# Pooled attention stages of a ViT layer: four couple-wide loops in place of seven pair-wide ones

### Which function is being tuned?

```python
def _mlp(x, W, b, g, be):
    return jax.nn.gelu(_ln(x @ W + b, g, be), approximate=False)
...
k = elu(heads(x @ Wk)) + 1        # q the same way, v without elu
kc, vc = (k, v)
for i in range(3):                # 36 -> 18 -> 9 -> 5 tokens an image
    kc = pair_mean(kc)            # padded to even length
    kc = _mlp(kc, pool_W[i], pool_b[i], pool_g[i], pool_be[i])
    vc = pair_mean(vc)
kc = kc / math.sqrt(kc.shape[2])
kv = einsum('bhnd,bhne->bhde', kc, vc)
out = einsum('bhnd,bhde->bhne', q, kv) / (sum(q * kc.sum(2)) + 1e-06)
for i in reversed(range(3)):
    out = _mlp(out, exp_W[i], exp_b[i], exp_g[i], exp_be[i])
...                               # output projection, residual, then a
...                               # mixture of 8 experts and a shared one
```

### What was edited?

The pooled stages work on couples of pairs, 768 columns to a VectorE or ScalarE instruction where it was 384, with two buffers (`ksq`, `kg`, `kz`) where there were three. The first stage's maps run inside the keys' loop, two couples behind. The Gelu loops of stages 0 and 1 each also hold the next stage's maps; the third Gelu loop stands alone. Keys and queries are projected couple by couple into bank pairs, and these loops are unrolled. Ln and Exp come in parts, so that the Gelu loop of the first columns need not wait for the last. The pooled values are projected inside the first joined loop. The preparation of the maps' weights is spread over the first four steps of the keys' loop, and the load of `wbd` is issued by GpSimd at the start and no longer by SyncE behind the patches.

```diff
+F_CHUNK, F_CHUNKS, F_BANK = (CHUNK, CHUNK // 2, K3 // 2), (3, 3, 2), (0, 2, 2)
+G_CHUNK, G_CHUNKS = (CHUNK, K2 // 2, K3), (3, 2, 1)
+R_FIRST, E_FIRST = (0, 3, 5, 6), (0, 2, 4, 5)
...
+        def ksq_act(act, i, m):
+            P, n, at = ks[i], F_CHUNK[i], F_BANK[i]
+            act.wait_ge(P.y_ps, 4 * (m + 1))
+            if m >= 2:
+                act.wait_ge(P.sums, 2 * (m - 1))
+            act.activation(ksq[:, m % 2, :, 0:n], psum[:, at:at + 2, 0:n], ACT.Square, bias=bias_of(i)).then_inc(P.y_sq, 1)
...
+        def kz_dve(dve, i, q):
+            c, j = divmod(q, COUPLES)
+            P, n = ks[i], G_CHUNK[i]
+            dve.wait_ge(P.rb_ps, q + 1)
+            if q >= 2:
+                dve.wait_ge(P.g_out, q - 1)
+            dve.tensor_tensor(kz[:, q % 2, :, 0:n], KBUF[i][:, 2 * j:2 * j + 2, c * n:c * n + n], psum[:, 4:6, 0:n],
+                              ALU.mult).then_inc(P.z_out, 1)
...
-            sp.wait_ge(consts_set, N_CONST)
-            for a in range(2):
-                sp.dma_start(wbd[64 * a:64 * a + 64, :, 64 * a:64 * a + 64], dram["maps"]).then_inc(wbd_in, 16)
...
+            for a in range(2):
+                pool.dma_start(wbd[64 * a:64 * a + 64, :, 64 * a:64 * a + 64], dram["maps"]).then_inc(wbd_in, 16)
...
+            for t in range(2, ALL):
+                pe.wait_ge(k_f[3], t - 1)
+                project(wk, k_f[0], 4 + 2 * (t % 2), t)
+                pooled_keys(t - 2)
+                if t >= 3:
+                    pooled_sums(t - 3)
...
+            for i in range(STAGES - 1):
+                count = G_CHUNKS[i] * COUPLES
+                if i:
+                    kb_pe(pe, i, 0)
+                kb_pe(pe, i, 1)
+                for q in range(count):
+                    if q + 2 < count:
+                        kb_pe(pe, i, q + 2)
+                    pe.wait_ge(ks[i].next_out, (i + 1) * (q + 1))
+                    kf_pe(pe, i + 1, q)
+                    if q:
+                        ks_pe(pe, i + 1, q - 1)
+                    if i == 0 and q < PAIRS:
+                        pooled_values(q)
+                ks_pe(pe, i + 1, count - 1)
+            for q in range(COUPLES):
+                kb_pe(pe, 2, q)
...
+                for q in range(count - 2):
+                    kg_act(act, i, q + 2)
+                    ksq_act(act, i + 1, q)
+                    if i == 0 and q < PAIRS:
+                        values_copy(q)
...
+            for t in range(ALL + 1):
+                if t < ALL:
+                    finish_map(k_f, kg[:, t % 2, :, :], 4 + 2 * (t % 2), t)
+                if t:
+                    pool_couple(t - 1)
+                if t >= 3:
+                    pooled_y(t - 3)
+                if t >= 4:
+                    pooled_var(t - 4)
+                prepare(t)
+                if t in (7, 10):
+                    dve.wait_ge(x1T_ready, TILES + 2)
+                    pooled_rows(t // 3 - 2)
```

More of the change, by code:

```diff
@@ L151, in build @@
         sq = view(arena_b, PAIRS * K3 + 2 * IMAGES * POOLED + 6 * CHUNK, [PAIRS, GROUP])
+        ring = PAIRS * K3 + 2 * IMAGES * POOLED
+        ksq = view(arena_b, ring, [2, 2, CHUNK])
+        kg = view(arena_b, ring + 4 * CHUNK, [2, 2, CHUNK])
+        kz = view(arena_b, ring + 8 * CHUNK, [2, 2, CHUNK])
         zb2 = view(arena_b, 0, [2, 2, CHUNK])
@@ L313, in shift_of @@
             return vecs[:, 12 + s:13 + s]
[L317 to L327, removed]
-                for a in range(2):
[L329 to L369, removed]
+        def r_part(act, n, first, last, var_out, count):
+            act.wait_ge(var_out, count)
+            cols = slice(first, last)
+            act.activation(var[:, cols], var[:, cols], ACT.Ln, bias=eps[:, :]).then_inc(r_log, 1)
+            act.wait_ge(r_log, n + 1)
+            act.activation(rstd[:, cols], var[:, cols], ACT.Exp, scale=-0.5, bias=rscale[:, :]).then_inc(r_exp, 1)
@@ L371, in split_dve, with r_cols @@
+        def r_cols(dve, n, parts, first, last):
+            dve.wait_ge(r_exp, parts)
+            dve.tensor_scalar(r_main[:, 0:last - first], rstd[:, first:last], 1.0, None, ALU.mult).then_inc(rchain, 1)
+            dve.wait_ge(rchain, n + 1)
+            dve.scalar_tensor_tensor(out=rsplit[:, first:last], in0=r_main[:, 0:last - first], scalar=rest_rows[:, 0:1],
+                                     in1=rstd[:, first:last], op0=ALU.mult, op1=ALU.subtract).then_inc(r_ready, 1)
         def split_dve(dve, src, dst, length, chain, n):
@@ L382, in split_dve @@
                                      ALU.subtract)
[L384 to L417, removed]
+        KBUF = (kp1, kp2, kc3)
@@ new lines, in sum_bank, with kf_pe @@
+        def sum_bank(i, c):
+            return 2 + c % 2 if i == 0 else 6 + c % 2 if i == 1 else 7 - c % 2
+        def kf_pe(pe, i, m):
+            c, j = divmod(m, COUPLES)
+            P, p, n, at = ks[i], 2 * j, F_CHUNK[i], F_BANK[i]
+            if m:
+                pe.wait_ge(P.y_out, m)
+            cols = slice(c * n, c * n + n)
+            if i < 2:
+                for h in range(2):
+                    for a in range(2):
+                        rows = slice(64 * a, 64 * a + 64)
+                        pe.matmul(bank[at + a][64 * h:64 * h + 64, 0:n], wbd[rows, i, 64 * a:64 * a + 64],
+                                  KBUF[i][rows, p + h, cols], start=True, stop=True).then_inc(P.y_ps, 1)
+            else:
+                for h in range(2):
+                    pe.matmul(bank[at + h][:, 0:n], wbd[:, i, :], KBUF[i][:, p + h, cols],
+                              start=True, stop=True).then_inc(P.y_ps, 2)
@@ new lines, in ks_pe @@
+        def ks_pe(pe, i, m):
+            c, j = divmod(m, COUPLES)
+            P, n = ks[i], F_CHUNK[i]
+            pe.wait_ge(P.y_sq, m + 1)
+            if j == 0 and c >= 2:
+                pe.wait_ge(P.var_out, c - 1)
+            for h in range(2):
+                p = 2 * j + h
+                rows = slice(32 * (p % 4), 32 * (p % 4) + 32)
+                pe.matmul(bank[sum_bank(i, c)][rows, 0:n], ind[:, p // 4, :], ksq[:, m % 2, h, 0:n],
+                          start=(p < 4), stop=(p + 4 >= PAIRS)).then_inc(P.sums, 1)
@@ new lines, in ksq_act, with ky_dve @@
+        def ksq_act(act, i, m):
[4 more added lines that the diff above has]
+            act.activation(ksq[:, m % 2, :, 0:n], psum[:, at:at + 2, 0:n], ACT.Square, bias=bias_of(i)).then_inc(P.y_sq, 1)
+        def ky_dve(dve, i, m):
+            c, j = divmod(m, COUPLES)
+            P, n, at = ks[i], F_CHUNK[i], F_BANK[i]
+            dve.wait_ge(P.y_sq, m + 1)
+            dve.tensor_scalar(KBUF[i][:, 2 * j:2 * j + 2, c * n:c * n + n], psum[:, at:at + 2, 0:n], bias_of(i), None,
+                              ALU.add).then_inc(P.y_out, 1)
@@ new lines, in kvar_dve, with kb_pe @@
+        def kvar_dve(dve, i, c):
+            P, n = ks[i], F_CHUNK[i]
+            dve.wait_ge(P.sums, 2 * COUPLES * (c + 1))
+            dve.tensor_copy(var[:, c * n:c * n + n], bank[sum_bank(i, c)][:, 0:n]).then_inc(P.var_out, 1)
+        def kb_pe(pe, i, q):
+            c, j = divmod(q, COUPLES)
+            P, n = ks[i], G_CHUNK[i]
+            if j == 0:
+                pe.wait_ge(r_ready, R_FIRST[i] + c + 1)
+            if q:
+                pe.wait_ge(P.z_out, q)
+            for h in range(2):
+                mm = pe.matmul(bank[4 + h][:, 0:n], sel[:, 2 * j + h, :], rsplit[:, c * n:c * n + n],
+                               start=True, stop=True)
+            mm.then_inc(P.rb_ps, 1)
@@ new lines, in kz_dve, with kg_act @@
+        def kz_dve(dve, i, q):
+            c, j = divmod(q, COUPLES)
+            P, n = ks[i], G_CHUNK[i]
+            dve.wait_ge(P.rb_ps, q + 1)
[3 more added lines that the diff above has]
+                              ALU.mult).then_inc(P.z_out, 1)
+        def kg_act(act, i, q):
+            c, j = divmod(q, COUPLES)
+            P, n = ks[i], G_CHUNK[i]
+            act.wait_ge(P.z_out, q + 1)
+            if i < 2 and q >= 2:
+                act.wait_ge(P.next_out, (i + 1) * (q - 1))
+            dst = kg[:, q % 2, :, 0:n] if i < 2 else kc3[:, 2 * j:2 * j + 2, :]
+            act.activation(dst, kz[:, q % 2, :, 0:n], ACT.Gelu, bias=shift_of(i), scale=gain_of(i)).then_inc(P.g_out, 1)
@@ new lines, in kpool_dve @@
+        def kpool_dve(dve, i, q):
+            c, j = divmod(q, COUPLES)
+            P, n = ks[i], G_CHUNK[i]
+            dve.wait_ge(P.g_out, q + 1)
+            if i == 0:
+                dve.tensor_tensor(kp2[:, 2 * j:2 * j + 2, c * (n // 2):(c + 1) * (n // 2)], kg[:, q % 2, :, 0:n:2],
+                                  kg[:, q % 2, :, 1:n:2], ALU.add).then_inc(P.next_out, 1)
+            else:
+                rows = kg[:, q % 2, :, 0:n].rearrange("p h (i r) -> p h i r", r=9)
+                dst = kc3[:, 2 * j:2 * j + 2, c * (K3 // 2):(c + 1) * (K3 // 2)].rearrange("p h (i r) -> p h i r", r=POOLED)
+                dve.tensor_tensor(dst[:, :, :, 0:4], rows[:, :, :, 0:8:2], rows[:, :, :, 1:8:2],
```

(270 more changed lines are left out.)

100 lines of the change are left out of this document (11 added, 89 removed).

### What did one profiled run look like?

How to read it: one execution, slowest core, us unless ns; L and a number is a source line. 1 busy time by engine, 2 the same in 40 slices (tenths; PEclk the granted TensorE clock), 3 DMA queues, 4 the chain that set the end, 5 groups by cost and what they waited for, 6 DMA issues and landing times.

```text
span 1030.4 us, 21485 instructions
## 1 busy us (share of the span) xinstructions
PE 826.6 (80%) x5562; PEld 525.4 (51%) x5563; DVE 753.6 (73%) x1712; ACT 468.6 (45%) x888; POOL 426.2 (41%) x537
## 2 busy tenths in 40 slices
PE   6899674349978886576868873899989999999995
PEld 5765121015567776211117772566656666666653
DVE  4579757763466767696876767889868888888884
ACT  2334464444422222466774452455545455555542
POOL 6068888888122228887000020671022232233232
PEclk9999895668999998698898965899999999999998
DMA  6444444444010002444400087113032122222211
GB/s 200 144 141 127 128 133 135 130 132 124 0 54 0 0 0 90 130 128 133 202 1 1 1 343 293 59 67 69 16 116 35 31 34 35 31 31 36 32 27 16
DMA packets 65524, 87.71 MB, mean 85 GB/s; under 512 B 13600, under 2 KB 51824, under 8 KB 64336
## 3 DMA queue, kind: packets, MB, share of 16 engines
q1 hardware_dynamic: 54816, 69.96, 21.4%
q0 software_dynamic: 9504, 14.73, 6.7%
q10 hardware_dynamic: 1168, 2.58, 1.0%
HBM read 53.74 MB, written 33.51 MB: 85 GB/s over the span
## 4 chain that ended last, share of the span: by engine, by line
PE 56%; DVE 24%; ACT 7%; issue 7%; DMA 4%; DVEq 1%; POOL 0%; SPq 0%; ACTq 0%; POOLq 0%
PE psum L1124 19%; PE psum L1143 9%; PE psum L1133 4%; DMA arena<-in_patches 3%; PE psum L1011 3%; PE psum L974 3%; DVE arena_b L490 3%; PE psum L860 2%; ACT arena_b L1248 2%; DVE arena L1565 2%; PE psum L1068 2%; PE psum L447 2%; DVE arena_b L1662 2%; PE psum L341 2%; PE psum L458 1%
## 5 line engine op out<-in xcount | busy, mean ns | idle before, releaser
L1124 PE MATMUL psum<-arena,xT 128*128 (+1 forms) x930 | 234.3, 383 | 11.6 <-issue 6.5
L845 POOL DMA_INDIRECT out<-orow,dest x44 | 79.4, 1804 | 189.3 <-DVE orow L1799 178.2
L1374 ACT ACTIVATE arena_b<-psum 128x256 f32<-128x256 f32 x186 | 71.5, 384 | 182.7 <-PE psum L1124 158.5
L1785 DVE SCALAR_TENSOR_TENSOR arena_b<-arena_b 128x256 f16<-128x256 f32 x372 | 141.1, 421 | 14.2
L1124 PEld LDWEIGHTS psum<-arena,xT 128*128 128x128 f16 x930 | 86.7, 99 | 82.6 <-issue 16.0
L1143 PE MATMUL psum<-arena,hidT 128*128 (+1 forms) x1116 | 127.6, 247 | 1.0 <-ACT hidT L1379 1.0
L1379 ACT ACTIVATE hidT<-psum 128x512 f16<-128x512 f16 x186 | 110.6, 595 | 10.2 <-PE psum L1133 9.4
L774 POOL TENSOR_TENSOR hidT<-stage,scale 128x512 f16<-128x512 f32 (+1 forms) x81 | 79.6, 982 | 67.0 <-DMA stage<-in_w 63.8
L1778 DVE TENSOR_SCALAR arena_b<-psum 128x256 f32<-128x256 f32 x186 | 78.8, 424 | 30.6 <-ACT arena_b L1374 28.1
L887 PE MATMUL psum<-arena 97*128 (+3 forms) x288 | 96.7, 497 | 1.9 <-DVE arena_b L409 1.4
L1143 PEld LDWEIGHTS psum<-arena,hidT 128*128 128x128 f16 x1116 | 90.3, 98 | 6.2 <-issue 1.3
(11 more groups left out here) (231 smaller groups left out, 1387.0 us busy)
## 6 DMA issues: line engine op xcount, KB each, us to landing
stage<-in_w SPq DMA_DIRECT2D x54, 256.0 KB, 2.9
arena<-parts SPq DMA_DIRECT2D x8, 1536.0 KB, 12.4
arena<-in_patches SPq DMA_DIRECT2D x18, 384.0 KB, 3.0
parts<-hidT SPq DMA_DIRECT2D x54, 128.0 KB, 2.4
parts<-stage SPq DMA_DIRECT2D x54, 128.0 KB, 2.5
stage<-in_w SPq DMA_DIRECT2D x27, 192.0 KB, 2.4
arena<-parts SPq DMA_DIRECT2D x8, 576.0 KB, 32.6
xrow<-slots SPq DMA_DIRECT2D x44, 96.0 KB, 1.9
```

The lines of the kernel that those rows point to most:

```text
L845: pool.indirect_dma_start(out[:, :], bass.IndirectOffsetOnAxis(dest[:, m, 0:1], 0), orow[:, m % 2, :], None, compute_op=ALU.add).then_inc( ...
L1124: mm = pe.matmul(bank[u][:, :], xT16[:, b, k, :], w13_all[:, ds(e * 2 * W13 + w * W13 + h * 2 * HIDDEN + u * 512, 512)], start=(k, h, w) = ...
L1785: dve.scalar_tensor_tensor(out=dst, in0=sgate[:, u, :], scalar=SILU_LIMIT, in1=sup[:, u, :], op0=ALU.min, op1=ALU.mult).then_inc(hid_parts, 1)
```

### How long did it take before?

| what | value |
|---|---|
| median of 3 runs | 1026.19 us (1024.0 to 1029.43) |
| the profiled execution, own time | 1032.22 us |
| its span in the profile | 1030.4 us |
| busy TensorE / VectorE / ScalarE / GpSimd | 826.6 / 753.6 / 468.6 / 426.2 us |
| mean granted TensorE clock | 0.906 |
| keys' loop | 64 to 116 us |
| pooled stages | 116 to 234 us |
| queries' loop | 234 to 285 us |

### What happened to the run time?

The edit cost 1.8% of the run time.

| | before | after |
|---|---|---|
| median | 1025.15 us (1024.0 to 1029.43, 4 runs) | 1044.0 us (1041.94 to 1045.3, 4 runs) |
| after to before | | 1.0179, 95% interval 1.0141 to 1.0216 |
| the profiled execution, own time | 1032.22 us | 1045.3 us |
| its span | 1030.4 us | 1043.3 us |
| mean granted TensorE clock | 0.906 | 0.877 |

A forecast was written before the change was run, and what follows sets the result against it. The compute chain would end about 34 us earlier (9, 16 and some 9), near 251, but GpSimd's first blocks at 261.3 bound the core's start, so 23 us counts: 1026.2 less 23 is 1003 us, range 996 to 1013.

The forecast's parts named there:

- The keys' loop with the first maps is bound by TensorE and takes about 69 us: Keys' loop joined with the first maps: TensorE-bound, about 69 us instead of 78.5, so 9 us less.
- The first joined loop takes 32 us instead of 48.5: First Gelu loop joined with the second maps, couple-wide: estimated 32 us instead of 48.5, so 16 us less.
- The second Gelu loop and the third maps save some 9 us: Second Gelu loop, VectorE's (23.11 of 26.00 us), joined by the third maps: some 9 us less with its tail.
- The queries keep their length: Queries' loop, with the keys' matmuls: TensorE's own, and it keeps its length.
- Of the gain only 23 us can reach the core: Attention core's start: of 34 us gained, only 23 reaches it, as GpSimd's first blocks stay at 261.3.
- The rival named as the strongest: Before the core: denser VectorE stream holds GpSimd up, core near 301, time 1042 us; slower in all given 0.05.
- the rival's quarter: GpSimd's operations until 254 us: each a quarter longer under the denser VectorE stream, putting the core near 301.

### Why was the prediction wrong?

The main cause of the slower time is an order on VectorE, not an amount of work. In the keys' loop the bias of the first stage's couple stands behind the clamp and pair sum of the newest keys' couple; TensorE's next maps need that bias, and the clamp needs a projection that TensorE has only just finished. With the bias moved ahead, and nothing else changed, the kernel took 1015.47 us instead of 1044.0, which is also faster than before the change (0.99, 0.9859 to 0.9942). The Trainium skill, PSUM — Partial Sum Buffer, "Engine vs sequencer instructions", says that VectorE's queue is strictly first in, first out. The trace agrees: VectorE stood idle 8.01 us ahead of a clamp whose Exp was not done, with a bias behind it that, for the last 5.3 us of them, needed nothing more.

The points of the prediction, one by one:

- **The keys' loop with the first maps is bound by TensorE and takes about 69 us: wrong.** It took 93.8 us, where the two loops had taken 78.5. This is the step that failed: engine totals (45.12 and 19.89 us of TensorE, about 55 of VectorE) were added as if the loop overlapped them, and who waits for whom within a step was not followed. In the kernel after the change TensorE's maps waited 20.5 us for the bias of the couple before, and the granted clock in the stretch was 0.80. With the bias first the loop took 69.2 us at 0.94; the figure fits the loop when its order lets the engines overlap. The Trainium skill, TensorE: Matmul & The Clock Gate, "What's actually happening", says that the clock is halved unless activity keeps it up. The rows agree: behind the four waits of 3.60 to 4.14 us that a projection follows, a couple's projection took 3.24 to 5.49 us for 2.85.
- **The first joined loop takes 32 us instead of 48.5: wrong.** It took 56.6. Here too the bias stood behind a product that needs TensorE's newest broadcast; TensorE waited 1.67 us in each step of 6.44 and ran at a granted clock of 0.54. With the bias ahead of the product the loop took 42.7 us, so some 11 us of the miss were not order but my sum: VectorE's 31.7 us were taken for the whole. What the sum left out, the latency between engines at both ends of the loop and the matmuls at half clock, is argued from the rows and was not tried apart.
- **The second Gelu loop and the third maps save some 9 us: right.** 34.3 us for 42.8, 8.5 less; with the bias first 30.1.
- **The queries keep their length: right.** 50.1 us for 51.2.
- **Of the gain only 23 us can reach the core, as GpSimd's first blocks come at 261.3: the mechanism right, but not reached by this change.** After the change they were ready at 261.9 and the core began at 300.7. With both biases first and the values projected ahead of the first joined loop the core did wait for them: blocks at 265.8, first matmul at 265.93, the time 1009.73 us. The limit lay 4.5 us later than I put it, since the splitting ended at 259.2 instead of 254.4.
- **The rival named as the strongest, GpSimd held up by the denser VectorE stream, 1042 us: the time came close, the cause was another.** GpSimd ended its splitting at 255.3 us, 0.9 later, and so nothing of the 15.8 us by which the core began later is GpSimd's doing; that the time fell near 1042 is luck. A small effect of the kind may exist: in the faster kernel with the bias first in the keys' loop the splitting ended at 262.7 us, 8.3 later than before; from 64 us on GpSimd was busy 166.5 us for 161.5, where the rival's quarter would have been 40. What makes it later was not tried.

The stages show 15.8 us of the 18.9 (core at 300.71 for 284.92). The rest is not to be found behind the core's start: from there to the end the profiled executions took 742.6 us after the change and 745.5 before, 2.9 less. That stretch took 734.2 to 745.5 us in the profiled executions of all six kernels, which don't differ there, so the remaining 3 us are within what runs differ by; what makes them differ stays open.

### What carries over to other kernels?

Where two loops are joined so that engines overlap, write down for each engine which instruction in its step waits for something made in the same step, and put the instructions that free another engine's buffers ahead of it. Busy sums bound such a loop from below only; a single instruction behind the wrong wait cost 28.5 us here, where the whole change with that order put right gained 9 (1015.47 us for 1024.27). A low TensorE clock in such a loop should first be read as a sign of waits, and the waits removed, before it is taken as a price of the form; in one loop here it stayed low even so.

### What did the runs show of the hardware?

- In the keys' loop a wait cost twice: with the bias first the loop lost 24.6 us, about as much as 15.6 us less waiting for it and 9.3 us less busy time of TensorE, as the granted clock rose from 0.80 to 0.94.
- The clock stayed low with waits of only 1.67 us in steps of 6.44 (granted 0.54 over the first joined loop), and came back, with the bias first, after a step in which TensorE had worked without a wait; the values' matmuls of a step then took 1.34 us for 2.50. But with the values ahead of the loop as well, a stretch with TensorE busy 13.98 of 18.00 us and waits of 0.58 to 1.38 us was granted 0.50, where one with 11.83 of 15.60 and waits of 0.43 to 2.43 had 0.97. So the waits of a stretch alone did not tell its clock here.
- Wider instructions took less time on VectorE for the same columns: the product of 768 columns took 951 ns, of 384 columns 544 ns. Strided pair sums of the keys gained more by their means, 849 ns for 384 results where 192 had taken 774 and 756; single ones ran from 544 to 1439 and from 345 to 1311 ns, so these means hold more than width.
- GpSimd's splitting, in which nothing was changed, ended at 254.4, 255.3, 255.9, 258.8, 259.2 and 262.7 us in six kernels, latest with the bias first in the keys' loop alone. Which traffic moves it was not tried.
